# Eight-pass hybrid block (attention, latent attention, feed-forward, scan, NF4, grouped attention): the order of loads and of the first projections around the pass boundary

## The edit

Six things are moved. (1) In the first passes the load of x for the residual is issued behind the stacks of `project_sync` in place of ahead of them. (2) In the second passes the two loads of x stand behind the stacks of `queries_sync`. (3) Ahead of the first second pass SyncE's queue issues only one of the two groups of key loads (six DMAs), and the other group is issued by ScalarE's queue; the eight value loads follow the first two groups of query stacks. (4) In front of the boundary into a first pass TensorE multiplies three of the four chunks of the values of tile 0. (5) In front of a boundary into a second pass it projects the first 256 of the 512 columns of the first query group. (6) In front of the first passes the last transpose of the layer norm waits until the weights are loaded. For this the last first pass and the first second pass have code of their own, outside the loops.

```diff
+def values_tensor(pe, m, t, chunks):
+    for c in chunks:
+        mm = pe.matmul(m.bank[:, 4 + t, :], m.xT[:, c, t * P:(t + 1) * P], m.wA[:, 2, c, :],
+                       start=(c == 0), stop=(c == NC - 1))
+    return mm
+
+def ahead_of_values_tensor(pe, m, s, a, i):
+    for t in range(NT - 1):
+        ln_turn(pe, m, s, i, t)
+    pe.wait_ge(a.w_loaded, 64)
+    ln_turn(pe, m, s, i, NT - 1)
+    values_tensor(pe, m, 0, range(NC - 1))
...
-    values(0)
+        values_tensor(pe, m, t, range(NC)).then_inc(a.v_made, 1)
+
+    values_tensor(pe, m, 0, range(NC - 1, NC)).then_inc(a.v_made, 1)
...
+def first_queries_tensor(pe, m, s, w, rows):
+    for c in range(NC):
+        mm = pe.matmul(m.bank[:, 0, rows], w[:, c, 0:P], m.xT[:, c, rows], start=(c == 0), stop=(c == NC - 1))
+    return mm
+
+def ahead_of_queries_tensor(pe, m, s, i, w):
+    pe.wait_ge(s.gqa_w_loaded, 32)
+    ln_tensor(pe, m, s, i)
+    first_queries_tensor(pe, m, s, w, slice(0, 2 * P))
+
 def queries_tensor(pe, m, s, a, w):
-    pe.wait_ge(s.gqa_w_loaded, 32)
-    for n in range(NC):
+    first_queries_tensor(pe, m, s, w, slice(2 * P, S)).then_inc(a.projected, 1)
+    for n in range(1, NC):
...
         def first_pass(sp, b, last, first=False):
+            sp.wait_ge(s.kv_stored, (NT + 3) * 16)
+            clear(sp, [s.kv_stored])
+            project_sync(sp, m, attA)
             sp.wait_ge(s.x_stored, 16)
             sp.dma_start(m.x[:, :, :], rows_of(t["x"][b])).then_inc(s.x_loaded, 16)
-            sp.wait_ge(s.kv_stored, (NT + 3) * 16)
-            clear(sp, [s.x_stored, s.kv_stored])
-            project_sync(sp, m, attA)
+            clear(sp, [s.x_stored])
...
-        def second_pass(sp, b, last):
+        def second_pass(sp, b, last, first=False):
+            queries_sync(sp, m, attG, 0, 2)
+            if first:
+                load_values(sp, b)
+            queries_sync(sp, m, attG, 2, NC)
             sp.wait_ge(s.x_stored, 16)
             sp.dma_start(m.x[:, :, :], rows_of(x_mid[b])).then_inc(s.x_loaded, 16)
             clear(sp, [s.x_stored])
             if not last:
                 sp.dma_start(m.next_x2, rows_of(x_mid[b + 1])).then_inc(s.next_loaded, 16)
-            queries_sync(sp, m, attG)
...
-            load_keys_values(sp, 0)
-            with turns(sp, B - 1) as b:
+            load_keys(sp, 0, range(1))
+            second_pass(sp, 0, False, True)
+            with turns(sp, B - 1, 1) as b:
                 second_pass(sp, b, False)
...
+            act.wait_ge(s.kv_stored, (NT + 3) * 16)
+            load_keys(act, 0, range(1, 2))
...
                 kv_tensor(pe, m, s, wgkv)
+                if last:
+                    ahead_of_queries_tensor(pe, m, s, LN_NEXT, wgq)
+                else:
+                    ahead_of_values_tensor(pe, m, s, attA, LN_NEXT)
                 next_pass(pe, "pe")
...
                 if not last:
-                    ln_tensor(pe, m, s, LN_NEXT2)
+                    ahead_of_queries_tensor(pe, m, s, LN_NEXT2, wgq)
                     next_pass(pe, "pe")
```

More of the change, by code:

```diff
@@ L911, in queries_scalar, with queries_sync @@
         act.activation(m.partsG[:, n % 2, 1, :], m.rqG[:, n % 2, :], ACT.Copy).then_inc(a.split2, 1)
-def queries_sync(sp, m, a):
-    for n in range(NC):
+def queries_sync(sp, m, a, lo, hi):
+    for n in range(lo, hi):
         for j, made in enumerate((a.split1, a.split2, a.stacked)):
@@ L1198, in kv_tensor @@
     values(NT - 1)
-    ln_tensor(pe, m, s, LN_NEXT)
 def kv_scalar(act, m, s):
@@ L1836, in load_g_weights, with load_keys, load_values @@
             sp.dma_start(wgo, t["Wo_gqa"].rearrange("(c p) n -> p c n", p=P)).then_inc(s.gqa_w_loaded, 16)
-        def load_keys_values(sp, b):
+        def load_keys(queue, b, groups):
             for j in range(3):
                 for slot in K_SLOTS[j]:
[L1841 to L1844, removed]
+                    for g in groups:
+                        queue.dma_start(m.kG[slot:6 * HD:6, B * g:B * g + B, :],
+                                        k_mid[:, j].rearrange("j (d h) s -> h d j s", h=KVH)[2 * b + g])\
+                             .then_inc(s.keys_loaded, 16)
+        def load_values(sp, b):
             for tile in range(NT):
@@ L1903, in second_pass @@
                 clear(sp, [s.keys_loaded, s.values_loaded])
-                load_keys_values(sp, b + 1)
+                load_keys(sp, b + 1, range(2))
+                load_values(sp, b + 1)
             sp.wait_ge(s.x_updated, 2 * NT)
@@ L2075, in _ @@
             setup_tensor(pe, m, s)
-            ln_tensor(pe, m, s, 1)
+            ahead_of_values_tensor(pe, m, s, attA, 1)
             next_pass(pe, "pe")
@@ L2102, in latent_ready, with first_pass_tensor @@
                     pe.wait_ge(s.klat_placed, GRP)
-            def first_pass_tensor(first):
+            def first_pass_tensor(last):
                 project_tensor(pe, m, s, attA)
@@ L2117, in first_pass_tensor @@
                 kv_tensor(pe, m, s, wgkv)
+                if last:
+                    ahead_of_queries_tensor(pe, m, s, LN_NEXT, wgq)
+                else:
+                    ahead_of_values_tensor(pe, m, s, attA, LN_NEXT)
                 next_pass(pe, "pe")
+            first_pass_tensor(False)
+            with turns(pe, B - 1, 1):
+                first_pass_tensor(False)
             first_pass_tensor(True)
-            with turns(pe, B, 1):
-                first_pass_tensor(False)
             def second_pass_tensor(last):
```

## What the kernel has to compute

```python
x = x + _L0_attn_a_ref(_layernorm(x), wq, wk, wv, wo)                  # causal, 32 heads of 16, rotary
x = x + _L0_ffn_ref(_layernorm(x), U1, V1, U2, V2, b1, b2)             # low rank, gated
x = x + _L0_attn_b_ref(_layernorm(x), ...)                             # latent attention, not causal
x = x + _L0_ffn_ref(_layernorm(x), U1, V1, U2, V2, b1, b2)
x = x + _L1_attn_a_ref(_layernorm(x), ...)                             # selective scan
x = x + _L1_ffn_ref(_layernorm(x), codes, absmax, bias)                # NF4 weights, 512x512
x = x + _L1_attn_b_ref(_layernorm(x), Wq, Wkv, Wo, bo)                 # grouped attention
x = x + _L1_ffn_ref(_layernorm(x), codes, absmax, bias)

# _L1_attn_b_ref: x is (4, 512, 512), all float32
    H, G = (32, 8)
    q = jnp.dot(x, Wq).reshape(b, t, H, HD).transpose(0, 2, 1, 3)
    kv = jnp.dot(x, Wkv).reshape(b, t, G, 2, HD).transpose(2, 3, 0, 1, 4)
    k, v = (kv[:, 0], kv[:, 1])
```

## Where the time went without the edit

| what | value |
|---|---|
| time, median of 3 (lowest, highest) | 3638.4 us (3636.19, 3640.46) |
| profiled execution: its time, its span | 3640.08 us, 3638.3 us |
| mean granted TensorE clock | 0.956 |
| TensorE matmul (PE) busy | 3296.9 us, 91% |
| VectorE (DVE) busy | 2321.1 us, 64% |
| ScalarE (ACT) busy | 1654.6 us, 45% |
| GpSimd (POOL) busy | 1094.1 us, 30% |
| chain that ended last | PE 74%, DVE 8%, ACT 7%, issue 5%, DMA 4%, SyncE's queue 2% |

### Its profile

How to read it: one execution, slowest core, us unless ns; L and a number is a source line. 1 busy time by engine, 2 the same in 40 slices (tenths; PEclk the granted TensorE clock), 3 DMA queues, 4 the chain that set the end, 5 groups by cost and what they waited for, 6 DMA issues and landing times.

```text
span 3638.3 us, 46029 instructions
## 1 busy us (share of the span) xinstructions
PE 3296.9 (91%) x17108; PEld 1661.9 (46%) x17152; DVE 2321.1 (64%) x3061; ACT 1654.6 (45%) x3015; POOL 1094.1 (30%) x828
## 2 busy tenths in 40 slices
PE   7989899999798999999789899997898997999999
PEld 3532336554323366544233565442335653444544
DVE  4558479856383699572736994737459955364554
ACT  1526367525254575243544762434537623352533
POOL 0079238610201287102001882010007830101010
PEclk8999999999989999999999999998999998998989
DMA  6020011040200110312000102220001122203020
GB/s 199 28 82 2 1 36 35 5 142 21 84 1 1 36 36 1 121 45 74 11 1 8 46 18 96 70 75 11 1 1 35 35 63 68 69 15 82 13 59 13
DMA packets 138677, 158.08 MB, mean 43 GB/s; under 512 B 49886, under 2 KB 99802, under 8 KB 138330
## 3 DMA queue, kind: packets, MB, share of 16 engines
q1 hardware_dynamic: 138457, 155.09, 13.6%
HBM read 101.43 MB, written 11.27 MB: 31 GB/s over the span
## 4 chain that ended last, share of the span: by engine, by line
PE 74%; DVE 8%; ACT 7%; issue 5%; DMA 4%; SPq 2%; ACTq 0%; POOL 0%; DVEq 0%; POOLq 0%
PE banks L653 8%; PE banks L636 7%; PE banks L604 6%; PE banks L1340 6%; PE banks L1350 5%; PE banks L1116 4%; DVE row_max L709 4%; DMA arena<-in_wo 3%; PE banks L1268 3%; PE banks L1255 3%; PE banks L957 3%; PE banks L811 3%; ACT arena L772 2%; PE banks L424 2%; PE banks L1106 2%
## 5 line engine op out<-in xcount | busy, mean ns | idle before, releaser
L772 ACT ACTIVATE arena<-banks 128x512 f32<-128x512 f32 (+1 forms) x1216 | 651.9, 577 | 573.4 <-PE banks L639 354.9
L709 DVE TENSOR_REDUCE row_max<-banks 128x1 f32<-128x384 f32 (+4 forms) x960 | 739.5, 792 | 234.8 <-PE banks L607 146.9
L403 POOL TENSOR_SCALAR ln_rstd<-ln_mean_var 128x1 f32<-128x1 f32 x112 | 42.3, 378 | 1945.3 <-DVE ln_mean_var L359 1945.3
L604 PE MATMUL banks<-arena 96*128 96x128 bf16 (+2 forms) x1504 | 474.7, 365 | 99.0 <-DVE arena L1013 40.0
L1503 POOL TENSOR_TENSOR arena<-arena 128x1024 f32<-128x1024 f32 x204 | 477.4, 2360 | 133.2 <-PE banks L1350 93.5
L636 PE MATMUL banks<-arena 128*128 128x512 bf16 (+4 forms) x1524 | 450.1, 336 | 39.4 <-ACT arena L772 21.7
L1459 ACT ACTIVATE banks<-arena,A 128x511 f32<-128x511 f32 x512 | 330.5, 679 | 60.1 <-DVE arena L1558 50.4
L604 PEld LDWEIGHTS banks<-arena 96*128 96x128 bf16 (+1 forms) x1536 | 146.7, 103 | 397.1 <-DVE row_max L709 219.0
L653 PE MATMUL banks<-arena 128*32 128x512 f32 (+3 forms) x3072 | 326.5, 498 | 0.9
L434 ACT ACTIVATE xT<-banks 128x512 f32<-128x512 f32 x144 | 84.9, 597 | 476.6 <-PE banks L415 476.6
L1340 PE MATMUL banks<-arena 128*128 128x128 f32 x2048 | 258.8, 280 | 45.4 <-ACT arena L1441 45.4
(11 more groups left out here) (204 smaller groups left out, 5082.9 us busy)
## 6 DMA issues: line engine op xcount, KB each, us to landing
arena<-arena SPq DMA_DIRECT2D x312, 128.0 KB
arena<-state_rows SPq DMA_DIRECT2D x48, 512.0 KB, 3.8
arena<-in_W_inT SPq DMA_DIRECT2D x8, 2048.0 KB, 10.8
arena<-in_W_outT SPq DMA_DIRECT2D x4, 2048.0 KB, 10.9
arena<-in_x SPq DMA_DIRECT2D x4, 1024.0 KB, 6.2
arena<-in_wq SPq DMA_DIRECT2D x4, 1024.0 KB, 5.6
arena<-in_wk SPq DMA_DIRECT2D x4, 1024.0 KB, 9.1
arena<-in_wv SPq DMA_DIRECT2D x4, 1024.0 KB, 11.4
```

Source lines behind the costliest of these rows:

```text
L604: mm = pe.matmul(bank[:, at], a.q(GRP * hg + g)[0:a.rows[0]][:, qt * P:(qt + 1) * P], a.k(GRP * hg + g)[0:a.rows[0]][:, 0:tile.width], sta ...
L709: dve.tensor_reduce(m.mx[:, hg % 2, v:v + a.pair * tile.heads], scores, AX.X, ALU.max).then_inc(a.maxed, 1)
L772: act.activation(a.probs[:, i % SLOTS, tile.all()], m.bank[:, a.second_bank(i), tile.all()], ACT.Exp, scale=a.scale).then_inc(a.exped, 1)
```

## Measured

The edit saved 0.57% of the run time.

The changed kernel takes 3617.8 us (median; lowest 3611.2, highest 3623.5) against 3637.7 us before on the same chip (3634.1 to 3640.5). The ratio is 0.9943, 95% interval 0.9932 to 0.9953: about 20.7 us faster. The forecast was 3608 us with a range of 3597 to 3624, a gain of 30 us.

The account below looks back on a forecast made before the run. TensorE, 91% busy, was taken to set the time, with stacks setting the attention's start behind seven of eight pass boundaries. Gains 12.0 + 10.3 + 12 less 3.8 gave 30.5 us: 3608 us, range 3597 to 3624.

Parts of the forecast that it names:

- The gap at the boundary and the low clock behind it: Three interior first-pass boundaries: three value chunks (2.6 us) cover TensorE's idle time and slow clock; 4.0 us each, 12.0 in all.
- The start of the kernel: Kernel start: 0.8 us given back, as the last transpose and its copy (about 0.55 us) now follow the weights.
- The second to fourth second pass: Their boundaries: half the first group (1.7 us) fills the gap, stacks and slow clock start earlier; 3.4 us each, 10.3 in all.
- The first second pass: Its start: half the keys on ScalarE's queue, first stack 10.2 us earlier, perhaps 2 more from less competition with x; 12 us.
- What is given back: Where the maxima's rows queue behind x loads that stand later in the same queue: about 3 us lost in all.
- the case that it named against itself: All eight passes: clock stays low, maxima's DMAs wait behind 2 MB of x (4 us), key issues block ScalarE; 3648 us.
- forward terms: Gains at interior first passes (12.0 us), second passes two to four (10.3) and first second pass (12).
- return: Loss subtracted from the gains: 0.8 us at kernel start and about 3 where the maxima's rows queue behind x; 3.8.

## Afterwards

### Why the prediction held its range, and which of its terms did not hold

The kernel became 20.7 us faster (ratio 0.9943). The outcome comes from two things of about that size: work and stacks that come earlier make the first score of the eight attentions 41.2 us earlier in all, and 1 MB or 2 MB of x, moved to just ahead of the first rows of the maxima, take more than half of it back, because the shifted scores of five attentions wait for these rows and TensorE then stays longer at the low clock. With only the load of x of the first passes put back ahead of the stacks, the ratio is 0.9886, which is 21 us more.

**The gap at the boundary and the low clock behind it (4.0 us in each interior first pass, 12.0 in all): right in sum, not in each.** The first score there came 1.8, 4.0 and 5.9 us earlier, 11.6 in all. The 4.0 had been read at one boundary, and that was the middle one of three, so the sum held by luck. Before the change TensorE was idle for 1.49, 2.04 and 2.63 us, and the eight value records behind took 3.69, 5.39 and 6.67, since the granted clock was low for 0, 3.4 and 6.8 us; after the change it was low in none:

```profile
775.04 3.69 PE L799 MATMUL banks<-arena,xT 128*128 128x512 f32 x8 [1.49 <-SPq L1819]
...
1513.79 5.39 PE L799 MATMUL banks<-arena,xT 128*128 128x512 f32 x8 [2.04 <-SPq L1819]
...
2255.72 6.67 PE L799 MATMUL banks<-arena,xT 128*128 128x512 f32 x8 [2.63 <-issue]
```

Stretches of the last of these boundaries, before (us; busy time of PE, PEld, DVE, ACT, POOL; granted clock; DMA share; GB/s):

```profile
2254.70:2261.60 6.90, 5.88 (x7) 2.52 (x8) 0.00 (x0) 0.00 (x0) 2.53 (x3) 0.51 0.55 169
```

and after:

```profile
2265.50:2272.40 6.90, 6.90 (x18) 3.07 (x17) 0.00 (x0) 0.60 (x1) 2.54 (x3) 1.00 0.07 14
```

In the same 6.9 us, of which the first 1.0 is still the gap before the change, TensorE runs 18 records and not 7: granted 0.51 there is the level of 1.2 GHz, 1.00 that of 2.4 GHz. The second, third and fourth second pass likewise lost the 3.4 us of low clock that followed their boundaries.

**The start of the kernel (0.8 us given back, since the last transpose now follows the weights): wrong in sign.** It came 2.8 us earlier. In the kernel before, the chain of waits puts the time up to 35.2 us down to the load of the last weights:

```profile
9.94 25.23 DMA arena<-in_wo
```

In the changed kernel the last transpose, which waits for these weights, is done and the value matmuls begin at 28.92, with SyncE's queue still issuing small loads until 34.8:

```profile
28.92 3.25 PE L797 MATMUL banks<-arena,xT 128*128 128x512 f32 x6
...
34.24 0.57 SPq L1674 DMA_DIRECT2D arena<-in_A_log  x1
...
35.66 1.12 PE L797 MATMUL banks<-arena,xT 128*128 128x512 f32 x2 [3.48 <-SPq L1844]
```

So the weights had landed by then, and three of the four chunks ran while TensorE would have waited; the release came only behind the queue's issues.

**The second to fourth second pass (3.4 us each, carried by TensorE's half group): right size, wrong carrier.** The stages got 3.5, 3.6 and 6.1 us shorter. But with TensorE's part alone the stages of the second and third changed by +1.1 and -0.9 us (plus is longer), and with the order of the loads alone by -0.3 and -0.1. Two paths of nearly one length end at the first score: TensorE's projections, and the stacks, which land behind 2 MB of x. Each part shortens one of them; only both together give 3.5. (Of the fourth pass's 6.1 us some 3.3 are not due to the change: in a kernel in which only the first passes were touched it was that much shorter too.)

**The first second pass (12 us through earlier stacks): the step forward was right, its worth was not.** The first score came 15.2 us earlier, the stage only 9.7 us. Of these the new place of keys and values is 3.2 us (with it undone the stage is 153.72 + 3.2 us, and the time of the kernel does not differ measurably), and the order of the loads of x alone gave 5.7. ScalarE, which now issues six key loads first, began to split the queries 19.5 us after the residual, as before (19.6): TensorE's earlier start brought nothing here.

**What is given back (3 us): mis-sized, and this is the step that failed.** The prediction had seen that the rows of the maxima would queue behind x, and put it at 3 us in all; the case that it named against itself, 4 us in each of eight passes, was nearer for five of them. The waits grew by 5.6, 4.0, 5.0 and 1.1 us in the first passes and by 3.4 in the first second pass, 19.1 us together. Behind the wait the attentions ran on for longer at the low clock: 20.5, 20.5, 20.5 and 17.1 us at their start where it had been 13.7, and in the second first pass a shifted score that is 2.5 us late became a stage that is 4.6 us longer. What the prediction had not looked at is the backlog. The last of 48 stack transfers, of 128 KB each, are issued just ahead of x, and the transfer engines are still busy with them. The further x was ahead of the rows, the shorter the wait: in the first passes 2.3 us ahead gave a wait of 8.9, 2.7 gave 7.8, 4.2 gave 7.0 and 5.0 gave 4.0. Three stretches of the changed kernel, columns as above:

```profile
828.00:833.00 5.00, 4.44 (x27) 2.42 (x26) 4.17 (x10) 0.00 (x0) 0.00 (x0) 0.50 0.81 218
833.00:836.50 3.50, 2.24 (x8) 0.39 (x6) 2.87 (x5) 0.00 (x0) 0.00 (x0) 0.50 0.78 205
836.50:840.00 3.50, 0.00 (x0) 0.00 (x0) 0.00 (x0) 0.00 (x0) 0.00 (x0) 0.50 0.07 25
```

The rows are issued at 833.02, the engines move 205 GB/s until 836.5, and 25 GB/s flow on until the rows have landed, with TensorE at rest; most packets of this trickle have 2 KB, as those of x do. With x ahead of the stacks the same stretch is empty when the rows are issued, and the first shifted score follows after 2.5 us:

```profile
826.00:829.00 3.00, 2.53 (x9) 0.52 (x8) 2.72 (x6) 0.00 (x0) 0.00 (x0) 0.50 0.01 3
```

It is not a matter of one queue: with x issued from ScalarE's queue at about the same time (1.0 to 3.6 us earlier in the pass) the waits were still 4.6 to 7.3 us, and the ratio 0.9922. The Trainium skill, DMA: Bandwidth & Descriptors, section "Issuing engines are not separate DMA queues", says that transfers run on the same 16 engines and interleave whichever engine started them; these waits agree.

The second, third and fourth second pass show the other side: there x is also issued ahead of the first rows, but the two loads of the second and third begin 8 us ahead (21.96 against 29.94 us after the residual, in the second), the one load of the fourth 6.4 us ahead, and the wait stays at 2.5 us.

So the forecast of 30 us was a sum of forward terms that was too small (34.3 against 41.2 us) and a return that was far too small (3.8 against some 24); the errors are 7 and 20 us, in opposite directions. That the time fell within the range was partly luck: with the forward terms as forecast (34) and the return as measured (24) the gain would have been 10 us, which lies outside it.

How the return divides between the wait and the low clock can be estimated from the attentions of the first passes of all eight kernels that were traced, 32 in all, from the first score to the attention's own residual. A least-squares fit of their lengths (with a third term for the low clock further on) gives 0.67 us for each us of the wait, and 0.35 for each us of low clock at their start; it meets the 32 to within 0.6 us. By it the waits of the changed kernel, 15.7 us longer in its four first passes, cost some 10.5 us there, and the low clock, 23.9 us longer, some 8; measured so, the four attentions together became 19.7 us longer. Wait and low clock mostly grew together, so this is an estimate and not a proof, and why the clock stays low for longer is open.

Left open too: why moving x behind the stacks costs 8 us on the kernel before (ratio 1.0022) and 21 beside the other parts. The execution of it that was traced has waits of 4.3 to 10.2 us and lost 19.9 us in the four attention stages, but it is the slowest of its runs, 10 us above their median, and no trace shows one near the median.

### What to carry to other kernels

A load that nothing needs soon is not free at any place of a queue: count the time from its issue to the next small transfer that an engine waits for, and add the backlog in front of it. Here 1 MB issued 2 to 5 us ahead, behind a row of stacks, made the wait 1.1 to 5.6 us longer, and 2 MB issued 8 us ahead cost nothing. Where two chains of about one length meet at a wait, shortening one shows little, and a part that measures as useless alone can be half of the gain.

### What the runs showed of the hardware

The low clock behind an idle gap is not the same each time, at the same place of the same code. A gap of 1.5 us was followed by none of it in one execution and by 3.4 us in two others, a gap of 1.7 by none and by 3.4; gaps of 2.0 to 2.3 were followed by 3.4, and gaps of 2.6 to 2.8 by 6.8. With the gap filled it was absent at all seven boundaries (three into first passes, four into second passes) of each of the five kernels that had TensorE's work moved ahead, and it was still there in both kernels that had only loads moved (3.4, 3.4 and 6.8 us in their first passes). The start of an attention runs at the low level although TensorE is idle for only a small part of it: it was busy for 2.53 of 3.00 us at a granted 0.50 in the last stretch shown above.

The two queues share the transfers: 1 MB of x from ScalarE's queue landed in 9.3 to 10.8 us while SyncE's stacks were under way, against 5.6 to 6.9 us in the kernel before, where it went out ahead of the stacks. From SyncE's own queue, behind the stacks, it took 8.6 to 11.6 us.
